# Causal attention with experts: second turn, output product and residual for two token tiles at once

### What does this kernel compute?

```python
x = hidden                                   # (2, 1024, 128)
xn = _layernorm(x)
# attention on xn, twice, each with a residual
def sdpa(q, k, v, mask):                     # 16 heads of 8, 4 of keys and values
    scores = einsum('bhqd,bhkd->bhqk', q, k) / sqrt(HD)
    probs = softmax(where(mask, scores, -1e30))
    return einsum('bhqk,bhkd->bhqd', probs, v)
s = xn
s = s + merge_heads(sdpa(q, k, v, causal)) @ g_wo      # q, k, v from rmsnorm(s, norm1_w)
s = s + merge_heads(sdpa(q, k, v, window of 32)) @ l_wo   # q, k, v from rmsnorm(s, norm2_w)
# experts on xn: 8 of them, top 4 by the router's logits
gate, up = split(einsum('nd,ejd->nej', xn, gate_up_proj) + gate_up_proj_bias)
act = (clip(up) + 1) * min(gate, 7) * sigmoid(1.702 * min(gate, 7))
f = einsum('ned,ne->nd', einsum('nei,edi->ned', act, down_proj) + down_proj_bias, combine)
out = x + s * silu(f)
```

### Which lines change?

The second turn, its copy, the output product and the residual of an even tile are no longer steps of their own. They are done together with those of the odd tile behind it, with one VectorE copy of 128x256 and one addition of 128x256 for the two. "o turn" and the division stay per tile. The even tile's list is `C_STEPS[:1]`, the odd one's all three. The semaphores count by two where a pair is done, the product goes to columns 256 to 511 of the bank, and the estimated loads of the two steps are set to 33 and 58 (TensorE) and 42 (VectorE), from which `schedule()` deals out the whole list anew.

```diff
--- before.py
+++ after.py
@@ -67,11 +67,11 @@
            "newton2", "rotate", "split", "copies", "turn", "kz")
 R_STEPS = ("compare", "max", "rank", "choose", "weigh", "wT0", "wT1")
 C_STEPS = ("o turn", "on turn", "out")
-TENSOR_LOAD = {"xT": 52, "project0": 82, "project1": 82, "wT0": 45, "wT1": 45, "o turn": 59, "on turn": 26, "out": 42}
+TENSOR_LOAD = {"xT": 52, "project0": 82, "project1": 82, "wT0": 45, "wT1": 45, "o turn": 59, "on turn": 33, "out": 58}
 VECTOR_LOAD = {"stats": 150, "std": 130, "norm": 111, "xT": 69, "project0": 80, "project1": 80, "low": 70, "swap": 132, "squares": 132, "sum": 162,
                "newton1": 120, "newton2": 100, "rotate": 82, "split": 132, "copies": 95, "turn": 0, "kz": 0,
                "compare": 125, "max": 45, "rank": 125, "choose": 90, "weigh": 90, "wT0": 69, "wT1": 69,
-               "o turn": 55, "on turn": 29, "out": 29}
+               "o turn": 55, "on turn": 42, "out": 42}
 TENSOR_ROOM, VECTOR_ROOM, MASKED, EVACUATED = 90, 225, 60, 69
 NW = (4 * E + 2 * E) // 4
 NGUW = E
@@ -167,7 +167,7 @@
     heads = sum((Q(qh, "stats", "norm") for qh in range(2, 7)), [])
     bodies = sum((Q(qh, "xT", "project1") + (Q(qh, "low", "low") if qh < 4 else []) + Q(qh, "swap", "turn") + (Q(qh, "kz", "kz") if qh >= 4 else [])
                   for qh in range(2, 6)), [])
-    queues = [[("C", p, k) for p in range(B * T) for k in C_STEPS], bodies, heads, R(0), R(1)]
+    queues = [[("C", p, k) for p in range(B * T) for k in C_STEPS[:1 + p % 2 * 2]], bodies, heads, R(0), R(1)]
     u = 4
     while any(queues):
         side = sum(key[-1] in TENSOR_LOAD for key in between[u])
@@ -687,7 +687,10 @@
                     side_bank(s_on, p + 1)
                 else:
                     pe.wait_ge(s_ex, 2 * NU)
-                    pe.wait_ge(s_x1, p)
+                    if p % 2 == 0:
+                        pe.wait_ge(s_x1, p)
+                    else:
+                        pe.wait_ge(s_on, p)
                 pe.wait_ge(s_o, p + 1)
                 for j in range(J):
                     last = nc.tensor.transpose(chain_bank(at)[:, j * 128:(j + 1) * 128], oT[:, p % 3, j * 128:(j + 1) * 128], ident)
@@ -699,7 +702,9 @@
                 else:
                     pe.wait_ge(s_ex, 2 * NU)
                 pe.wait_ge(s_on, p + 1)
-                nc.tensor.transpose(chain_bank(at)[:, 0:128], on[:, p % 2, :], ident).then_inc(s_ont, 1)
+                for i in range(2):
+                    last = nc.tensor.transpose(chain_bank(at)[:, i * 128:(i + 1) * 128], on[:, i, :], ident)
+                last.then_inc(s_ont, 2)
 
             def project_out(p, at):
                 if chain_bank(at) is SIDE:
@@ -707,7 +712,9 @@
                 else:
                     pe.wait_ge(s_ex, 2 * NU)
                 pe.wait_ge(s_ons, p + 1)
-                nc.tensor.matmul(chain_bank(at)[:, 128:256], onT[:, p % 2, :], wo["g"][:, :], start=True, stop=True).then_inc(s_wo, 1)
+                for i in range(2):
+                    last = nc.tensor.matmul(chain_bank(at)[:, 256 + i * 128:256 + (i + 1) * 128], onT[:, i, :], wo["g"][:, :], start=True, stop=True)
+                last.then_inc(s_wo, 2)
 
             def global_step(u):
 
@@ -1213,12 +1220,12 @@
 
             def on_evacuate(p, at):
                 dve.wait_ge(s_ont, p + 1)
-                nc.vector.tensor_copy(onT[:, p % 2, :], chain_bank(at)[:, 0:128]).then_inc(s_ons, 1)
+                nc.vector.tensor_copy(onT[:, :, :].rearrange("p a b -> p (a b)"), chain_bank(at)[:, 0:256]).then_inc(s_ons, 2)
 
             def residual(p, at):
                 dve.wait_ge(s_wo, p + 1)
-                xt = x[:, p // T, p % T, :]
-                nc.vector.tensor_tensor(xt, chain_bank(at)[:, 128:256], xt, ALU.add).then_inc(s_x1, 1)
+                xt = x[:, p // T, p % T - 1:p % T + 1, :].rearrange("p a d -> p (a d)")
+                nc.vector.tensor_tensor(xt, chain_bank(at)[:, 256:512], xt, ALU.add).then_inc(s_x1, 2)
 
             def global_step(u):
                 if u in CHAIN:
```

### Where does the old version spend its time?

The page is one execution under the profiler, slowest core; times in us unless marked ns, Lnnn a source line. Parts: engine busy times, 40 slices in busy tenths (PEclk is TensorE's granted clock), DMA queues, the critical chain, the costliest instruction groups (busy, mean ns, idle before and its releaser), DMA issues.

```text
span 387.8 us, 6170 instructions
## 1 busy us (share of the span) xinstructions
PE 349.7 (90%) x2185; PEld 158.0 (41%) x2185; DVE 300.0 (77%) x721; ACT 243.1 (63%) x304; POOL 10.4 (3%) x26
## 2 busy tenths in 40 slices
PE   1888799999999998998999799997999999999993
PEld 1653123323223323323554445644444554545451
DVE  5886956885864775786999997799996996859783
ACT  1679878999998999894364263633636354463631
POOL 7300000000000000000000000000000000000000
PEclk9999989999999999999999999999999999999997
DMA  5965210021003027104203152030133410300000
GB/s 155 311 93 220 36 35 3 0 36 34 2 3 69 0 93 197 15 3 81 15 6 108 32 97 63 3 100 11 34 52 79 140 63 3 108 2 27 1 2 27
DMA packets 54414, 22.84 MB, mean 59 GB/s; under 512 B 40112, under 2 KB 50016, under 8 KB 54128
## 3 DMA queue, kind: packets, MB, share of 16 engines
q1 hardware_dynamic: 54384, 22.44, 24.1%
HBM read 13.16 MB, written 1.11 MB: 37 GB/s over the span
## 4 chain that ended last, share of the span: by engine, by line
PE 68%; DVE 14%; ACT 12%; issue 4%; DMA 2%; DVEq 0%; ACTq 0%
PE ps L800 17%; PE ps L681 13%; PE ps L828 11%; PE ps L668 5%; ACT P L897 4%; PE ps L760 3%; PE ps L621 3%; PE ps L653 3%; ACT L925 2%; PE ps L693 2%; ACT P L925 2%; PE ps L710 1%; DVE P L1271 1%; ACT P L908 1%; DVE oT L1232 1%
## 5 line engine op out<-in xcount | busy, mean ns | idle before, releaser
L897 ACT ACTIVATE P<-ps 128x1024 f32<-128x1024 f32 x144 | 135.0, 1045 | 11.9 <-PE ps L668 11.3
L925 ACT ACTIVATE P<-ps,gub 128x512 f32<-128x512 f32 x64 | 43.2, 687 | 65.4 <-PE ps L800 64.2
L681 PE MATMUL ps<-P,v 128*32 128x512 f32 x576 | 77.6, 611 | 1.1 <-DVE oT L1232 1.1
L828 PE MATMUL ps<-P,dnT 128*128 128x512 f32 x128 | 65.7, 596 | 0.1
L1262 DVE TENSOR_SCALAR P<-ps,gub 128x512 f32<-128x512 f32 x64 | 47.7, 745 | 11.2 <-PE ps L800 11.2
L800 PE MATMUL ps<-xh,guh 128*128 128x512 f16 x128 | 48.7, 380 | 4.4 <-ACT P L925 4.4
L800 PE MATMUL ps<-xl,guh 128*128 128x512 f16 x128 | 48.5, 379 | 0.0
L800 PE MATMUL ps<-xh,gul 128*128 128x512 f16 x128 | 48.5, 379 | 0.0
L1271 DVE SCALAR_TENSOR_TENSOR P<-P,wb 128x512 f32<-128x512 f32 x64 | 43.7, 683 | 4.5 <-ACT P L925 4.2
L1274 DVE SCALAR_TENSOR_TENSOR P<-P 128x512 f32<-128x512 f32 x64 | 44.3, 692 | 2.2
L668 PE MATMUL ps<-qkT 32*128 32x512 f16 x288 | 28.9, 389 | 4.1 <-ACT P L897 3.7
(11 more groups left out here) (157 smaller groups left out, 429.8 us busy)
## 6 DMA issues: line engine op xcount, KB each, us to landing
wb<-combine_rows SPq DMA_DIRECT2D x8, 1024.0 KB, 5.8
P<-_L_ffn_gate_up_proj_dram SPq DMA_DIRECT2D x4, 512.0 KB, 6.7
vb<-kz SPq DMA_DIRECT2D x2, 1024.0 KB, 6.3
xs<-in_L_attn_hidden_dram SPq DMA_DIRECT2D x4, 256.0 KB, 3.9
P<-in_L_ffn_down_proj_dram SPq DMA_DIRECT2D x1, 1024.0 KB
qkT<-stk SPq DMA_TRANSPOSE x32, 2.5
kz<-qkT SPq DMA_DIRECT2D x16, 32.0 KB, 2.0
vb<-v SPq DMA_DIRECT2D x32, 9.0 KB, 1.9
```

What stands on the lines that cost most here:

```text
L681: last = nc.tensor.matmul(OB[32 * c:32 * c + 32, :], v[:, b, kt, c, :], P[:, u % 4, c * 512:(c + 1) * 512], start=first, stop=u in ENDS)
L828: nc.tensor.matmul(Y, dnT[:, r, :], up[:, m % 4, :], start=False, stop=r == E * IT - 1).then_inc(s_dn, 1)
L897: nc.scalar.activation(P[:, u % 4, part * 1024:(part + 1) * 1024], PAIR[(2 * u + part) % 3], ACT.Exp, scale=EXP_SCALE).then_inc(s_ex, 1)
L925: nc.scalar.activation(act_in[:, n % 4, :], RING[(2 * n) % 3], ACT.Silu, scale=ALPHA / ACC, bias=gub[:, e, i:i + 1]).then_inc(s_gs, 1)
```

### What were the times without the change?

| | before |
|---|---|
| median of 3 runs | 389.66 us (388.83 to 391.18) |
| the profiled execution | 389.51 us, span 387.8 us |
| TensorE products busy (PE) | 349.7 us (90%) |
| VectorE busy (DVE) | 300.0 us (77%) |
| ScalarE busy (ACT) | 243.1 us (63%) |
| chain that ended last | PE 68%, DVE 14%, ACT 12%, issue 4%, DMA 2% |

### Faster or slower?

The kernel now needs 0.82% less time.

| | before | after |
|---|---|---|
| median | 389.15 us (386.67 to 391.36, 15 runs) | 385.19 us (383.38 to 388.31, 15 runs) |
| ratio, with its 95% interval | 1 | 0.9918 [0.9893, 0.9944] |
| the profiled execution's span | 387.8 us | 384.5 us |
| TensorE products busy | 349.7 us (90%) | 346.9 us (90%) |
| VectorE busy | 300.0 us (77%) | 298.8 us (78%) |

By the ratio the kernel is faster by 0.82%, which is 3.2 us of 389.15 us; the two medians lie 4.0 us apart, the means of the same runs (388.83 and 385.60 us) 3.2 us, and the spans of the two profiles 3.3 us. The text goes by 3.2 us.

What follows compares the result with a forecast made beforehand. The prediction took TensorE and ScalarE both to set the pace in the causal attention stage. Its terms 1.2 + 1.3 - 0.2 = 2.3 us led from 389.66 to 387.3 us, range 384.9 to 390.3 us.

Steps and rivals of the forecast that it cites:

- The price of the steps: Causal stage, TensorE's chain: two joined turns 0.41 us instead of 0.52, two products 0.6 to 0.8 instead of 0.84.
- the work saved by the pairing shortens the middle of the stage: Causal attention's middle: seven pairs save 1.1 to 2.5 us of TensorE work, ScalarE hides part, 1.2 us counted.
- The dealing anew: Causal stage's list of side steps: filled anew, it might ready a batch's heads later; named only as a risk, about 391.8 us.
- off the path: VectorE in the causal stage: its shorter list was said not to affect the time; no gain counted.
- The end of the stage: Causal attention's end: last even tile's turn waits 0.84 us, its product 1.24 us; riding with the odd tile's gains 1.3 us.
- What comes back in the expert stage: Expert stage: the steps that move there cost TensorE about 0.2 us.
- The way to a slower end: Causal stage: a wait for the transposing transfer like the 4.13 us one appears a second time, giving about 391.8 us.

### Why was the prediction right in direction and size, and wrong about the source?

The forecast was 387.3 us, a gain of 2.3 us; measured were 385.19 us and a ratio of 0.9918, a gain of 3.2 us. The stage of causal attention runs in 72 units (a query tile and a key tile each), and a list says in which unit each side step falls: second turns and output products of finished tiles, projections, the router. The change joins the second turns and output products of two tiles, and it also makes the program deal out the whole list anew. The main cause of the measured outcome is the new dealing; the pairing as such brought a third of the gain in the profiles. With the pairs put into the old list, every other step in its old unit, the kernel took 387.37 us (0.9956 [0.9921, 0.999]). With the new list for the other steps and every tile's turn and product done alone again it took 383.29 us (0.9846 [0.9804, 0.9888]), no slower than the changed kernel. In the profiles, the pairs in the old list save 1.65 us at the end of the stage, give 0.33 us back in the expert stage and lose 0.2 us in the middle: 1.1 us of 3.3. By the timed ratio it is 1.7 us of 3.2, with an interval of 0.4 to 3.1.

Point by point:

- **The price of the steps was right.** It had put two turns at 0.41 us and two products at 0.6 to 0.8 us. The chain of the changed kernel shows 0.37 (once 0.41) and 0.64 us, so a pair saves TensorE 0.31 to 0.35 us, the upper end of its 0.15 to 0.35.
- **The step that failed: that the work saved by the pairing shortens the middle of the stage.** The prediction saw that ScalarE hides a part, and counted 1.2 us. The last exponential did start 1.06 us earlier, but for another reason. With the pairs in the old list, the stretch from unit 17's exponential to the last took 109.76 us, and 109.56 us before: nothing was gained. The reason is a unit's slack. Without a side step TensorE needs 0.99 us for the value products and about 0.33 us for the scores of a unit, while ScalarE's two exponentials take about 1.81 us from start to start. So about 0.5 us of side work in a unit is hidden. A single turn (0.26 us) or product (0.42 us) that is alone in its unit fits; the pair of products, 0.64 us, doesn't, and neither does a small step together with the eight products of the causal mask (0.67 us), which the first key tile of each query tile needs. With the even tiles' turns and products left out of the computation, 4.1 us of small steps were gone and 1.31 us came out of it: nothing in the six units where the step was alone, 0.09 to 0.42 us in each of the six where it was not, and 0.24 us at the very end. Doing one turn and one product of each joined pair twice put 1.9 us more into the large steps and cost 1.46 us. In the old list the 1.31 us gained by the removed small steps and 1.51 us lost to the enlarged ones (2.2 us of work) cancel. The slack gives where a step costs and where not; it doesn't give each size, as a joined product alone in its unit cost 0.08 to 0.23 us, and no run varied the slack itself.
- **The dealing anew was treated only as a risk, and VectorE was called off the path.** The dealing is the source of the gain in the middle: the pairs alone gave nothing there, and the new list without pairs keeps the gain. Most of what it changes is in which units TensorE has to wait for VectorE. Before, two projections waited 0.6 us each for VectorE's copy of their input (L1096), once because VectorE did a comparison of the router first, and two steps waited for its copy of the router's weights (L1204), since they use the same bank. TensorE's waits for VectorE from 65 to 176 us (in total, times, longest), before and after:

```profile
PE ps L621 <- DVE xT L1096: 1.2, 2, 0.6
PE ps L710 <- DVE wT L1204: 0.5, 1, 0.5
PE ps L681 <- DVE oT L1232: 0.5, 2, 0.2
PE ps L693 <- DVE wT L1204: 0.4, 1, 0.4
PE ps L702 <- DVE on L1210: 0.3, 1, 0.3
```

```profile
PE ps L621 <- DVE xT L1103: 0.6, 1, 0.6
PE ps L706 <- DVE on L1217: 0.3, 1, 0.3
PE ps L696 <- DVE oT L1239: 0.2, 1, 0.2
```

  That is 2.9 us before and 1.1 us after. With the pairs in the old list it is still 2.6 us, and with the new list and no pairs 1.2 us. Not all of the 1.8 us can come through, since ScalarE hides part of them too; no run removed one of these waits alone, so how the 1.06 us divides among the moved steps stays open.
- **The end of the stage was seen, but misread in its rows and sized too small.** The prediction took idle times of 0.84 and 1.24 us for waits of the last even tile's turn and product, and counted 1.3 us. Those rows are of the weight loads (PEld), and value products ran during most of that time: the turn started at 176.56 us, and the value products ahead of it ended at 176.62 us. TensorE's products were thus not idle ahead of that turn at all, and 0.36 us ahead of that product; the router's turn behind them waited another 0.23 us for VectorE's residual. Measured, it is 5.97 to 3.05 us from the last exponential to the first expert product, 2.92 us. Three parts: the even tile's steps 1.65 us (with only the last pair joined; by the starts in the traces 0.68 us for the two steps, 0.7 us for the two waits and 0.3 us because the value products then run in one block), the router's last turn of weights moved behind the stage 0.67 us (with this step moved as well), and the remaining 0.60 us, for which TensorE's shorter backlog at the last exponential stands and no run of its own. The first was the prediction's, the other two belong to the dealing, which it left out. They don't need the pairing either: with the new list and no pairs the end took 3.05 us too.
- **What comes back in the expert stage was put at 0.2 us and is 0.77 us**: 0.33 us for the even tile's share and 0.44 us for the router's step. There the measured time is that of the moved steps in full.
- **The way to a slower end did not occur.** The long wait for the transposing transfer, 4.13 us before, was there once in the changed kernel too (4.21 us), and not a second time. The 391.8 us given for it also don't follow from its terms: 387.3 + 4.13 is 391.4.

That the forecast came near the measured time is thus partly luck: 1.2 us for an effect that is absent stood in for a gain of 1.06 us from the dealing, and the other misses were +1.6 us at the end and -0.6 us behind it.

Open: whether a kernel without pairs is really faster than the changed one. Their timed intervals do not overlap (0.9846 [0.9804, 0.9888] and 0.9918 [0.9893, 0.9944]), but the former has three executions only, and it also deals its chain steps by another rule. Stretch by stretch its profile is 0.24 us shorter in the middle and 0.34 us behind the stage. Open too is why the last pair alone, 1.3 us shorter in its profile up to the 49th expert product, timed the same as before (1.0 [0.9972, 1.0028]).

### What carries over to other kernels?

Where two engines pace a stage together, side work costs only what exceeds the slack of its unit: add up all side work of the unit, compare the sum with that slack before counting saved work, and beware of joining two steps that fit into one that doesn't. Look as well for units in which one engine waits for a step that the other does too late in its order: moving such a step can be worth more than making one cheaper. When a change lets a program deal the work out anew, compare the two lists and separate the two effects: the new feature in the old list, and the new list without the feature. Read the end of a stage by itself, since there the other engine has finished and hides nothing.

### What did the runs show of the hardware?

- The same product costs TensorE differently by its neighbours. Between scores and value products the single output product took 0.42 us of the chain; between gate and up products it took 0.22 us. The traces show what goes with it: the timeline of the kernel before at 158 us, then at 196 us, TensorE's products (PE) and weight loads (PEld).

```profile
158.44 0.39 PE L668 MATMUL ps<-qkT 32*128 32x512 f16 x4
158.76 0.30 PEld L710 LDWEIGHTS ps<-wo_g,onT 128*128 128x128 f32 x2 [0.23 <-issue]
158.76 0.49 PE L710 MATMUL ps<-wo_g,onT 128*128 128x128 f32 x2
...
159.18 0.64 PE L681 MATMUL ps<-P,v 128*32 128x512 f32 x4
```

```profile
195.78 0.38 PE L800 MATMUL ps<-xh,gul 128*128 128x512 f16 x1
195.78 0.41 PEld L710 LDWEIGHTS ps<-wo_g,onT 128*128 128x128 f32 x2
196.00 0.38 PE L710 MATMUL ps<-wo_g,onT 128*128 128x128 f32 x2
...
196.22 0.38 PE L800 MATMUL ps<-xh,guh 128*128 128x512 f16 x1
```

  In the expert stage the weight load starts 0.22 us ahead of its product, under a product that also uses all 128 rows; behind the scores, products of 32 rows, it isn't seen ahead of it. That the load accounts for the 0.20 us between the two is likely by its size, and no run tested it. The Trainium skill, page "TensorE: Matmul & The Clock Gate", section "The mechanism", says that LDWEIGHTS overlaps with matmuls in flight only where the row groups differ; the same section also lets a load into the background weight buffer be pulled ahead. This trace shows an overlap where the row groups don't differ (load at 195.78 us, under the product of the same start), which agrees with the second and not with the first, so here the measurement decides.
- The first of the transposing transfers behind 44.4 us let TensorE wait until 48.55 us before and 48.63 us after, and only until 46.79 us (one turn and one product of each pair done twice) and 47.10 us (new list, steps apart) in two other executions. In the first two TensorE sat idle for 1.99 and 2.07 us ahead of its next products, and then its granted clock fell to 1.2 GHz for a part of 50 to 60 us. In all eight traces the clock fell near 50 us in the six where this idle time was 1.76 to 2.21 us, and did not in the two where it was 0.24 and 0.25 us. These windows are of the kernel before and of the new list with the steps apart:

```profile
50.00:60.00 10.00, 9.17 (x67) 2.97 (x63) 4.64 (x12) 8.52 (x10) 0.00 (x0) 0.88 0.08 17
```

```profile
50.00:60.00 10.00, 9.96 (x86) 3.34 (x89) 8.19 (x40) 9.57 (x12) 0.00 (x0) 1.00 0.08 19
```

  From the first exponential to that of unit 10 it was 22.05 us in the changed kernel with the late transfer, and 20.24 us without it in the kernel that differs from it only by one turn and one product more in each pair. So one transfer, which lands early or late by the execution, moves a run by about 2 us, as much as the change under study, and profiles have to be compared stretch by stretch.
